# Sparse attention's top-32 selection: VectorE's operations reordered, maxima and mask taken in halves

### What is the reference?

```python
iq = (x @ w_iq.T + b_iq).reshape(B, S, 4, 64)
ik = x @ w_ik.T + b_ik
iw = x @ w_iw.T + b_iw
head_scores = relu(einsum('bqhd,bkd->bhqk', iq, ik))
index_scores = einsum('bhqk,bqh->bqk', head_scores, iw)
_, top_idx = top_k(index_scores, 32)           # 32 keys of 2048 for each query
attn_bias = where(mask_of(top_idx), 0.0, -inf)
logits = einsum('bqd,bkd->bqk', Q, K) * scale + attn_bias
attn_out = einsum('bqk,bkd->bqd', softmax(logits), V)
return attn_out @ w_o.T + b_o
```

### Which lines change?

The maxima run over spans of 64 columns within each half of the keys (stride 16 instead of 32), first the half whose sums are done first. The update of the earlier tile's rows stands between the last maximum and the operation that needs it. The mask is written in two instructions, the upper half first. The flag's reduction stands between the two masked logits. VectorE no longer waits for the row minimum at the end of a tile; ScalarE waits for it itself. The semaphore `cut` counts two a tile.

```diff
@@ -2566,7 +2566,7 @@
                     pool.wait_ge(added.sem, added.ready(LATE * n + LATE - 1))
                     sum_units(n + 1, 1 - par, range(FREE))
 
-                    pool.wait_ge(cut.sem, cut.ready(n))
+                    pool.wait_ge(cut.sem, cut.ready(HALVES * n + 1))
                     sum_units(n + 1, 1 - par, range(FREE, STEPS))
                 if ahead > 1:
                     pool.wait_ge(scored.sem, scored.ready(UNITS * (n + 1) + UNITS - 1))
@@ -2698,6 +2698,7 @@
                     nc.scalar.activation(relu[:, k, :], relu[:, k, :], ACT.Copy, scale=early_weights[:, h:h + 1]).then_inc(weighed.sem, 1)
 
             def exponentials(n):
+                act.wait_ge(row_least.sem, row_least.ready(n))
                 act.wait_ge(masked.sem, masked.ready(n))
                 nc.scalar.activation(prob[:, :], prob[:, :], ACT.Exp, bias=least[:, :], scale=-1.0, accum_out=total[:, :]).then_inc(exped.sem, 1)
 
@@ -2782,11 +2783,16 @@
                     steps[0] = 0
 
                 add_late_units(n, par)
-                dve.wait_ge(added.sem, added.ready(LATE * n + LATE - 1))
-                dve.sem_inc(vdone, 1)
                 restart()
-                for k in range(SPANS):
-                    last = nc.vector.max(cand[:, k, :], score[:, par, :].rearrange("p (j k) -> p k j", k=SPANS)[:, k, :])
+                for half in range(HALVES):
+                    spans = score[:, par, side(half)].rearrange("p (j k) -> p k j", k=SPANS // HALVES)
+
+                    dve.wait_ge(added.sem, added.ready(LATE * n + LATE - HALVES + half))
+                    dve.sem_inc(vdone, 1)
+                    steps[0] += 1
+                    dve.wait_ge(vdone, steps[0])
+                    for k in range(SPANS // HALVES):
+                        last = nc.vector.max(cand[:, half * SPANS // HALVES + k, :], spans[:, k, :])
                 link(last)
                 link(nc.vector.tensor_reduce(eighth[:, :], cand[:, :, 7], AX, ALU.max))
                 every = cand[:, :, :].rearrange("p g k -> p (g k)")
@@ -2795,28 +2801,34 @@
                     link(nc.vector.match_replace(every, best[:, :], every, NONE))
                     if behind and r == 0:
                         invert_totals(n - 1)
-                link(nc.vector.max(after[:, :], every))
+                nc.vector.max(after[:, :], every).then_inc(vdone, 1)
                 if behind:
                     finish_rows(n - 1)
+                steps[0] += 1
+                dve.wait_ge(vdone, steps[0])
                 nc.vector.scalar_tensor_tensor(unsure[:, :], after[:, 0:1], eighth[:, :], best[:, 7:8], ALU.max, ALU.is_ge)\
                     .then_inc(flagged.sem, 1)
                 if behind:
 
                     dve.wait_ge(prob_t.sem, prob_t.ready(2 * n - 1))
-                nc.vector.tensor_scalar(prob[:, :], score[:, par, :], best[:, 7:8], -MASKED, ALU.is_lt, ALU.mult).then_inc(cut.sem, 1)
-                dve.wait_ge(cut.sem, cut.ready(n))
+                for half in (1, 0):
+                    nc.vector.tensor_scalar(prob[:, side(half)], score[:, par, side(half)], best[:, 7:8], -MASKED, ALU.is_lt, ALU.mult)\
+                        .then_inc(cut.sem, 1)
+                dve.wait_ge(cut.sem, cut.ready(HALVES * n))
                 dve.wait_ge(late_logits.sem, late_logits.ready(n))
                 dve.sem_inc(vdone, 1)
                 steps[0] += 1
                 dve.wait_ge(vdone, steps[0])
-                link(masked_logits(1, -NONE))
+                masked_logits(1, -NONE).then_inc(vdone, 1)
                 dve.wait_ge(flags_in, 16 * n + 16)
+                nc.vector.tensor_reduce(again[:, :], unsure_row[:, :], AX, ALU.max).then_inc(vdone, 1)
+                dve.wait_ge(cut.sem, cut.ready(HALVES * n + 1))
                 dve.wait_ge(logits.sem, logits.ready(n))
-                nc.vector.tensor_reduce(again[:, :], unsure_row[:, :], AX, ALU.max).then_inc(vdone, 1)
+                dve.sem_inc(vdone, 1)
+                steps[0] += 3
+                dve.wait_ge(vdone, steps[0])
                 masked_logits(0, half_least[:, :]).then_inc(row_least.sem, 1)
 
-                steps[0] += 1
-                dve.wait_ge(vdone, steps[0])
                 restart()
                 with dve.If(dve.value_load(again[0:1, 0:1], min_val=0, max_val=1) != 0):
 
@@ -2831,7 +2843,6 @@
                     link(masked_logits(1, -NONE))
                     link(masked_logits(0, half_least[:, :]))
                     restart()
-                dve.wait_ge(row_least.sem, row_least.ready(n))
                 dve.sem_inc(masked.sem, 1)
 
             def masked_logits(half, least_before):
```

### What did one profiled run look like?

How to read it: one execution, slowest core, us unless ns; L and a number is a source line. 1 busy time by engine, 2 the same in 40 slices (tenths; PEclk the granted TensorE clock), 3 DMA queues, 4 the chain that set the end, 5 groups by cost and what they waited for, 6 DMA issues and landing times. The chain is left out here.

```text
span 2177.1 us, 27252 instructions
## 1 busy us (share of the span) xinstructions
PE 1566.5 (72%) x6887; PEld 1095.8 (50%) x6887; DVE 1537.5 (71%) x3991; ACT 1124.0 (52%) x1695; POOL 934.2 (43%) x772
## 2 busy tenths in 40 slices
PE   3879964848765898376547888867678888877572
PEld 3357752324522676255335666545455666654551
DVE  6227858485631686576975999899649889986778
ACT  2416643553332565224534888856248888853254
POOL 1645870140046487211114776644127666632021
PEclk9979986979677899677868999988879999988586
DMA  7322325000011332200010000000000000000001
GB/s 283 121 80 69 101 72 240 1 0 0 1 33 45 98 100 70 84 1 1 0 39 1 1 0 0 0 0 0 0 0 1 0 0 0 0 1 1 1 0 39
DMA packets 39524, 80.76 MB, mean 37 GB/s; under 512 B 13328, under 2 KB 21520, under 8 KB 38800
## 3 DMA queue, kind: packets, MB, share of 16 engines
q1 hardware_dynamic: 29072, 56.61, 7.5%
q0 software_dynamic: 9216, 19.02, 2.7%
q10 hardware_dynamic: 1152, 4.19, 0.5%
HBM read 39.64 MB, written 40.14 MB: 37 GB/s over the span
## 5 line engine op out<-in xcount | busy, mean ns | idle before, releaser
L2613 PE MATMUL ea_p_s<-e_ikt,ea_iqs 128*128 128x512 f32 x1024 | 298.7, 436 | 33.2 <-ACT ea_relu L2691 25.5
L2691 ACT ACTIVATE ea_relu<-ea_p_s 128x1024 f32<-128x1024 f32 x256 | 249.9, 1031 | 90.5 <-PE ea_p_s L2613 90.2
L2556 POOL TENSOR_TENSOR ea_score<-ea_relu,ea_score 128x1024 f32<-128x1024 f32 x96 | 227.9, 2390 | 90.8 <-DVE ea_prob L2806 86.4
L2613 PEld LDWEIGHTS ea_p_s<-e_ikt,ea_iqs 128*128 128x128 f32 x1024 | 193.3, 196 | 117.3 <-issue 38.9
L2556 POOL TENSOR_TENSOR ea_score<-ea_relu,e_tiebreak 128x1024 f32<-128x1024 f32 x64 | 151.2, 2381 | 101.7 <-DVE ea_score L2767 93.5
L2789 DVE MAX8 ea_cand<-ea_score 128x8 f32<-128x64 f32 x1024 | 183.1, 263 | 7.7 <-DVE ea_score L2767 7.7
L2698 ACT ACTIVATE ea_relu<-ea_relu,ea_early_weights 128x1024 f32<-128x1024 f32 x160 | 181.0, 1160 | 5.8 <-POOL ea_early_weights L2542 5.8
L2767 DVE SCALAR_TENSOR_TENSOR ea_score<-ea_relu,e_iw,ea_score 128x1024 f32<-128x1024 f32 x96 | 125.4, 1360 | 59.7 <-POOL ea_score L2556 40.3
L2619 PE MATMUL ea_p_l<-e_kt,ea_qs 128*128 128x512 f32 x256 | 128.3, 608 | 12.8 <-DVE g_x L2852 12.8
L2627 PE MATMUL ea_p_l<-g_ident,ea_prob 128*128 128x128 f32 x512 | 71.3, 299 | 81.2 <-ACT ea_prob L2702 81.2
L2634 PE MATMUL ea_p_l<-ea_probt,e_v 128*128 128x128 f32 x1024 | 124.9, 281 | 6.8 <-ACT ea_probt L2709 6.8
(11 more groups left out here) (710 smaller groups left out, 4183.7 us busy)
## 6 DMA issues: line engine op xcount, KB each, us to landing
x_slots<-early_zeros SPq DMA_DIRECT2D x16, 650.0 KB, 7.5
y_rows<-early_zeros SPq DMA_DIRECT2D x16, 512.0 KB, 11.4
ae_rows<-x_slots SPq DMA_DIRECT2D x8, 650.0 KB, 5.3
ce_rows<-x_slots SPq DMA_DIRECT2D x8, 650.0 KB, 5.4
ae_weights<-w_top SPq DMA_DIRECT2D x16, 256.0 KB, 3.0
ce_weights<-w_top SPq DMA_DIRECT2D x16, 256.0 KB, 2.8
g_x<-x SPq DMA_DIRECT2D x4, 512.0 KB, 6.0
af_w1t<-w1t_top SPq DMA_DIRECT2D x1, 2048.0 KB, 8.9
```

The source lines that it names most:

```text
L2556: nc.gpsimd.tensor_tensor(part, relu[:, k, :], part if k >= HALVES else tiebreak[:, side(k)], ALU.add)\
L2613: last = nc.tensor.matmul(p_s[:, k % 2, c * GROUP:(c + 1) * GROUP], iqs[:, h, :], ikt[:, part, at:at + GROUP], start=(part == 0), stop=(pa ...
L2691: nc.scalar.activation(relu[:, k, :], p_s[:, k % 2, :], ACT.Relu).then_inc(rectified.sem, 1)
```

### How fast was the old version?

| | |
|---|---|
| time, median of 3 | 2178.59 us |
| profiled execution, its time | 2178.87 us |
| its span | 2177.1 us |
| mean granted TensorE clock | 0.864 |
| TensorE matmul busy | 1566.5 us (72%) |
| VectorE busy | 1537.5 us (71%) |
| ScalarE busy | 1124.0 us (52%) |
| GpSimd busy | 934.2 us (43%) |

### What was predicted before the run?

The prediction took VectorE, idle mostly on waits for its own results, to bound the selection. Its terms, 20.5 + 3 + 9 - 5 = 27 us, off 2178.6 us gave 2152 us, range 2126 to 2177.

### What happened to the run time?

Faster: a run takes 1.6% less time than it did.

The kernel after takes 2142.76 us (median of 4 runs, 2136.38 to 2147.59) against 2177.82 us (median of 4) before. The ratio is 0.9839 with a 95% interval of 0.9814 to 0.9865, 35 us less. The profiled execution took 2140.86 us, its span is 2139.1 us against 2177.1, and the mean granted clock is 0.864 in both. One more run of the kernel before, among those timed beside the experiments, took 2224.57 us at a granted clock of 0.768 and is left out of every median here.

A forecast was written before the change was run, and what follows sets the result against it.

The forecast's parts named there:

- VectorE sets the pace where the change acts, and its pauses come off the end: In a steady stretch of the selection VectorE is busy 72.53 of 80 us; pauses it loses should shorten the kernel.
- The condition that TensorE and ScalarE keep about 10 us of slack in 80: Proviso for the saving: TensorE, busy 69.94 of 80 us, and ScalarE, busy 67.06, keep about 10 us of slack.
- The pauses ahead of the maxima, the masked logits and the row update, 20.5 us: VectorE's self-waits before the maxima (7.7 us), masked logits (7.2) and row update (5.6) are removed, saving 20.5 us.
- Half of the flag's pause, 3 us: Of 6.4 us before the flag's reduction about half returns, as the second masked logits now wait for it: 3 us saved.
- Half of the time behind the row minimum, 9 us: Of 18.7 us before the first late addition, half is saved: sequencer work can run under a 1.3 us operation.
- 5 us against it, for the split mask and a second wait in the maxima: Cost of 5 us set for the second mask instruction and the new wait between the two halves of the maxima.
- The number of repeated tiles, unchanged in the sum: Tiles redone when one span holds eight top scores, a lottery: one before; none after gives about 2130 us, two about 2174.
- the sum of 27 us: Net saving over VectorE's removed pauses and the costs set against them: 20.5 + 3 + 9 - 5 = 27 us.

### Why was the prediction right, and where its terms were off?

The main cause of the measured outcome (2142.76 us, 35 us less, ratio 0.9839 with an interval of 0.9814 to 0.9865) is that VectorE, which set the pace of the attention's 32 tiles, no longer stands still behind its own results. That VectorE set the pace shows at ScalarE's exponentials, which in the kernel before waited 0.40 us for VectorE in each steady tile and in the kernel after found the row minimum ready for 1.03 us. A steady tile went from 20.16 to 19.02 us. It would have gone further, but a loop through ScalarE and TensorE allows no less than 19.02 us.

- **VectorE sets the pace where the change acts, and its pauses come off the end: right as far as it went.** With only the maxima taken within halves, the kernel took 2160.28 us and 19.70 us a tile, just what VectorE saved. With only the wait for the row minimum moved, it took 2167.84 us and 19.89 us a tile.
- **The condition that TensorE and ScalarE keep about 10 us of slack in 80: this step failed.** It took the idle share of each engine for slack. Both engines stand in one loop: exponentials, transposes and their copies, weighing, rectifying, the output's copy, projection, logits, two groups of score units, the rectifying of the last, next exponentials. Its length is 19.02 us, against a tile of 20.16, so the slack was 1.1 us a tile, or 4.5 in 80. The exponentials of neighbouring tiles started 19.02 us apart in the kernel after, in the one with the row minimum's wait put back on VectorE, and in the one where most of GpSimd's fourth sum was left out. The tile fell to 18.70 us when ScalarE's copy of the attended output was put ahead of two weighings, which took a 0.33 us wait out of this loop and touched neither VectorE nor GpSimd (2134.67 us). There VectorE is a limit again: the exponentials start 0.11 us after the row minimum.
- **The pauses ahead of the maxima, the masked logits and the row update, 20.5 us: right.** In the run with the row minimum's wait put back, VectorE's stretches at these places were 0.32, 0.18 and 0.24 us a tile shorter than before, together 0.73 us, or 23 us over 32 tiles, with the cost of the split mask (below) taken off in the second of them. Each gives more than its idle time of 0.24, 0.22 and 0.15 us, because the operations, with no wait between them, also overlap by some 0.08 us.
- **Half of the flag's pause, 3 us: too small.** The stretch from the first masked logits to the second shrank from 1.67 to 1.44 us, 7 us over 32 tiles.
- **Half of the time behind the row minimum, 9 us: the size was right, its worth was not.** Alone, moving that wait gave 11 us (0.27 us a tile), and the rest stayed because the sequencer's branch and loop work is longer than the operation that covers it. Beside the other parts it shortened VectorE's stretch by 0.37 us a tile, and at the end it gave nothing: with the wait put back the kernel took 2137.56 us.
- **5 us against it, for the split mask and a second wait in the maxima: wrong in sign for the maxima.** Over spans of stride 16 instead of 32, a maximum took 255 ns instead of 263 in the mean, and the wait between the halves did not show: all 32 of a tile took 5.59 us against 5.78, 6 us less over 32 tiles. The split mask did cost what was set for it: its two halves took 1.40 us against 1.28 in one, 0.12 us a tile or 4 us over 32 tiles.
- **Not foreseen: VectorE meets GpSimd.** VectorE reached the mask earlier in the tile, while GpSimd was still at its fourth sum, and stood 0.41 us a tile until that sum ended. In the end that cost nothing: with the fourth sum cut to 8 columns the hold was gone and a tile still took 19.02 us.
- **The number of repeated tiles, unchanged in the sum: right, and by chance, as the prediction itself said.** One tile of 32 was done over, before and after, though another one. How much can hang on it showed when most of GpSimd's fourth sum was left out of the scores: five tiles were done over, and the kernel took 2227.07 us.

That the sum of 27 us came near the 35 is partly luck, two errors of opposite sign. Without the hold at the mask, VectorE's own path in a tile became 1.56 us shorter (1.14 us, the tile's gain, and the 0.41 us of the hold), some 50 us over 32 tiles and nearly twice the forecast, because the terms for the flag, the maxima, the row minimum and the pauses were all too small. Of this the loop through ScalarE and TensorE, which the prediction did not have, took some 13 us back. The time forecast was 2152 us.

### What carries over to other kernels?

An engine that is busy 87% of a steady stretch is no safe 13% away from being the limit: follow one engine's in-order queue from an operation to the same operation one turn later, through all engines that it hands over to, and take that length as the floor. When a change removes pauses from the pacing engine, add them up only down to that floor; below it each part alone looks good, and together they give less than their sum (here 0.46 us a tile for the maxima alone, 0.06 us beside the rest). Among removed pauses, the cheapest to find were operations that waited for the one just ahead while an independent one stood a few lines below.

### What did the runs show of the hardware?

- An operation of VectorE can be held by GpSimd without any semaphore between them. The mask (an operation with one input, 741 ns for 128x1024, 1280 ns for 128x2048) was held in 25 of the 32 tiles of the kernel after, each time until GpSimd's sum ended (within 0.02 us by the record of the operation in front). The Trainium skill, page "SBUF — State Buffer", section "Who interferes with whom", says that GpSimd shares a port pair with VectorE, that `tensor_scalar` in a two-port mode takes it, and that the second to come fully blocks until the first is through. The trace agrees: the hold ended with the sum, and was gone (210 ns in the median, 220 at most) when that sum was cut short.
- The hold does not appear as idle time. It is booked on the instruction in front: 210 ns became 390 ns in the median and 1122 at most, and counted as busy.
- The other way round, GpSimd's copy of 128x128 of the queries took 0.29 us in the median before and 0.79 us after (1.36 at most in both). In the kernel after it falls under one of VectorE's additions, which have two inputs in SBUF, in every second tile. Each of GpSimd's small copies that took longer than usual began during such an addition and ended 0.04 to 0.26 us after it (57 of 57 in the kernel after, 30 of 30 before).
- What a wait of VectorE for its own last result cost depended on what stood beside it. With no wait between them, two operations overlapped by some 0.08 us. With nothing but the wait between them, as in the rounds, there was 0.035 us of idle time. With more semaphore instructions there it was 0.15 us (row update), 0.22 (masked logits), 0.23 (the flag's reduction) and 0.24 (the maxima). The one tile that the kernel before did over has the masked logits behind the mask with the wait alone: 0.035 us. That the further instructions make the difference is argued from these rows; no run took only them away.
